# A cross-attention kernel on eight cores: K's first block placed ahead of Q's, a key chunk normalised in halves, output products split into rounded parts

## The chip, the cores and the metric

The kernel runs on the 8 cores of one Trainium2 chip. Each core computes one of the 8 batch elements, and the cores exchange nothing. The metric is the device time in microseconds of the slowest core.

## What is computed

One layer of cross-attention with layer norm on the keys' side. Per core: x is 112 x 512, the context 375 x 512, four weight matrices 512 x 512, 16 heads of 32 columns.

```python
a = _layer_norm(audio_kv, ln_gamma, ln_beta)
Q = (hidden_states @ Wq.T).reshape(B, Tt, HEADS, HEAD_DIM).transpose(0, 2, 1, 3)
K = (a @ Wk.T).reshape(B, Ta, HEADS, HEAD_DIM).transpose(0, 2, 1, 3)
V = (a @ Wv.T).reshape(B, Ta, HEADS, HEAD_DIM).transpose(0, 2, 1, 3)
scores = jnp.einsum('bhtd,bhsd->bhts', Q, K) * scale
scores = jnp.where(mask, scores, jnp.float32(-jnp.inf))
attn = jax.nn.softmax(scores, axis=-1)
out = jnp.einsum('bhts,bhsd->bhtd', attn, V)
out = out @ Wo.T
return hidden_states + jnp.tanh(gate) * out
```

## The kernel before

Everything is written out by hand: each engine has its own list of instructions, executed in order, and semaphores (`wait_ge`, `then_inc`) tie them together. PE is TensorE, ACT is ScalarE, DVE is VectorE, POOL is GpSimd, SP only issues transfers.

**Tiles.** The 375 keys are three chunks of 128, 128 and 119 rows. The 512 columns of the model are four blocks k of 128, along which the projections are summed. The 16 heads are four quads q of four heads. The output has two halves of 256 columns.

**Precision.** The products with K's and V's weights are made in parts: a matrix is rounded to fp32r (`_hi`), the difference to the fp32 value is the second part (`_lo`), and `part3` adds hi·hi, hi·lo and lo·hi. Each of the three is one product of PE. Q, the scores, P times V and the output product run in fp32, where each product shows as two records in the profile.

**Start.** SP issues the keys (the last chunk in two transfers, 112 rows and 7 rows, L169 and L170), then the weights' blocks, alternating Wk and Wq, then Wv, Wo and x. ACT issues the small table (gamma, beta, gate) and the mask. While these land, PE runs products of zeros (`keep_busy`, L348), 36 ahead of the mask's product (L221) and 28 behind it. DVE takes each chunk's statistics (L508 to L516), POOL the inverse deviation (L625) and a shift (L632); ACT normalises chunks 0 and 1 (L430), DVE chunk 2 (L521) in one instruction. PE transposes each chunk in four blocks (L226), with 12 and 6 fillers between the chunks. When block k of all chunks is transposed, ACT multiplies it with gamma and rounds it (`zt_hi`, L448), and DVE makes the rest (`zt_lo`, L531). POOL rounds all four blocks of Wk (L637), ACT those of Wv (L453), DVE makes the second parts (L536, L540). PE takes Q's block 0 (`project_q(0)`, L213), K's block 0 (`project_k_first`, L234: three products hi·hi, then a wait for `zt_lo`, since the fourth bank still holds transposed keys), Q's block 1, K's block 1 (L203 to L205), Q's blocks 2 and 3, and the rest of K and V.

**Middle.** Per quad: four products of scores (L284), DVE adds the mask and finds the maxima (L555), ACT takes the exponentials (L462), DVE the inverse sums (L561), which POOL spreads (L642). Products of V stand between them on PE. PE transposes P (`transpose_p(q, c)`, L301), DVE and ACT copy it out of PSUM (L566, L468). The transposes of P use few banks in turn, so those of (1, 0) wait for the copy of (0, 0) by DVE.

**Tail.** `times_v(q)` (L329) gives a quad's output, DVE scales it with the inverse sums (`scale_o`, L572) into `ot`. `project_out(half, q)` (L341) is one fp32 product with the 256 columns of Wo's half. Quads 0 and 1 of both halves stand ahead of `times_v(3)`, quads 2 and 3 behind it, the halves in alternation. DVE adds the residual per half (L579), and SP issues the two stores (L175).

Of the kernel before, what the change touches and what calls it, by code (L numbers as in the profile page):

```python
# [5 lines left out]
F32 = mybir.dt.float32  # L6
F32R = mybir.dt.float32r
U8 = mybir.dt.uint8
BF16 = mybir.dt.bfloat16
ALU = mybir.AluOpType  # L10
# [16 lines left out]
def build(nc, x, xT, ctx_in, mask, wqT, wkT, wvT, woT, small, out):  # L27
# [16 lines left out]
    with ExitStack() as stack:  # L44
# [8 lines left out]
        wv, wv_hi, wv_lo = sb("wv", [128, KB, D]), sb("wv_hi", [128, KB, D], F32R), sb("wv_lo", [128, KB, D], F32R)  # L53
        wo = sb("wo", [128, KB, D])

# [34 lines left out]

        ot = sb("ot", [128, Q, T])
        rows = sb("rows", [T, 2, HALF])

# [34 lines left out]
        max_ready, inv_ready, spread_ready = sem("max_ready"), sem("inv_ready"), sem("spread_ready")  # L128
        o_ready, y_ready = sem("o_ready"), sem("y_ready")

        zeros_ready, half_ready, ones_ready = sem("zeros_ready"), sem("half_ready"), sem("ones_ready")
        ident_zero, ident_ready, rstd_ready = sem("ident_zero"), sem("ident_ready"), sem("rstd_ready")
        shift_ready, wkh_pool = sem("shift_ready"), sem("wkh_pool")
        i_done, inv_t_ready = sem("i_done"), sem("inv_t_ready")


        Z_ACT, Z_DVE = (0, 1), (2,)
        PT_BY_ACT = ((0, 1), (1, 1), (2, 0), (2, 2), (3, 1))
        PT_BY_DVE = tuple((q, c) for q in range(Q) for c in range(C) if (q, c) not in PT_BY_ACT)

        def wait_z(eng, c):
            if c in Z_DVE:
                eng.wait_ge(z_dve, Z_DVE.index(c) + 1)
            else:
                eng.wait_ge(z_act, Z_ACT.index(c) + 1)

# [9 lines left out]
        def _(sp):  # L156
# [10 lines left out]
            def load_last_keys():  # L167
                first = 128 * (C - 1)
                sp.dma_start(z[0:EVEN, C - 1, :], ctx_in[first:first + EVEN, :]).then_inc(ctx_loaded[C - 1], DMA)  # L169
                sp.dma_start(z[EVEN:KEYS[C - 1], C - 1, :], ctx_in[first + EVEN:S, :]).then_inc(ctx_loaded[C - 1], DMA)  # L170

# [24 lines left out]
            store(0)  # L196
            store(1)
            sp.wait_ge(out_stored, 2 * DMA)

        @block.tensor  # L200
        def _(pe):
# [21 lines left out]
            def transpose_z(c):  # L223
                wait_z(pe, c)
                for k in range(KB):
                    mm = nc.tensor.transpose(banks[:, Z_BANKS[k], 128 * c:128 * c + KEYS[c]],  # L226
                                             z[0:KEYS[c], c, 128 * k:128 * (k + 1)], ident[0:KEYS[c], 0:KEYS[c]])
                    if c == C - 1:
                        mm.then_inc(z_done, 1)

            def project_k_first():
# [7 lines left out]
                pe.wait_ge(zh_ready[0], 1)  # L239
                pe.wait_ge(wkh_pool, 1)  # L240
                for q in range(Q - 1):
# [91 lines left out]
            def project_out(half, q):  # L333
                if q == 0:

                    wait_pt(pe, Q - 1, 0)
                    pe.wait_ge(wo_loaded[0], DMA)
                if q == 2:
                    pe.wait_ge(wo_loaded[1], DMA)
                pe.wait_ge(o_ready, q + 1)  # L340
                mm = nc.tensor.matmul(banks[0:T, Y_BANKS[half], 0:HALF], ot[:, q, :], wo[:, q, HALF * half:HALF * (half + 1)],  # L341
                                      start=(q == 0), stop=(q == Q - 1))
                if q == Q - 1:
                    mm.then_inc(y_done, 1)

# [12 lines left out]
            keep_busy(FILL)  # L358
            transpose_z(2)
            project_q(0)  # L360
            project_k_first()
            project_q(1)
# [43 lines left out]
            transpose_p(3, 2)  # L406
            project_out(0, 0)
            project_out(1, 0)
            project_out(0, 1)
            project_out(1, 1)  # L410
            times_v(3)
            project_out(0, 2)
            project_out(1, 2)
            project_out(0, 3)
            project_out(1, 3)

        @block.scalar
        def _(act):
# [22 lines left out]
            def copy_q():  # L441
                act.wait_ge(q_done, 1)
                nc.scalar.activation(q_sb[:, :, :], banks[:, Q_BANK, 0:Q * T], ACT.Copy).then_inc(q_ready, 1)

            def high_z(k):
# [25 lines left out]
            def copy_inverses():  # L471
                act.wait_ge(i_done, 1)
                nc.scalar.activation(inv_t[:, :, :], banks[:, INV_BANK, 0:Q * T], ACT.Copy).then_inc(inv_t_ready, 1)

            act.dma_start(small_sb[:, :], small).then_inc(small_loaded, DMA)
            act.dma_start(mask_u8[:, :], mask).then_inc(mask_loaded, DMA)
            gate()
# [3 lines left out]
            normalise_z(0)  # L481
            normalise_z(1)
            for k in range(KB):
                high_z(k)
# [16 lines left out]
            copy_pt(2, 2)  # L501
            copy_pt(3, 1)

        @block.vector
        def _(dve):
# [11 lines left out]

            def normalise_z(c):
                rows_c = slice(0, KEYS[c])
                dve.wait_ge(rstd_ready, c + 1)  # L520
                nc.vector.tensor_scalar(z[rows_c, c, :], z[rows_c, c, :], mv[rows_c, c, 0:1], rstd[rows_c, c:c + 1], ALU.subtract,  # L521
                                        ALU.mult).then_inc(z_dve, 1)

# [10 lines left out]
            def low_wk(k):  # L534
                dve.wait_ge(wkh_pool, k + 1)
                nc.vector.tensor_tensor(wk_lo[:, k, :], wk[:, k, :], wk_hi[:, k, :].bitcast(F32), ALU.subtract).then_inc(wkl_dve, 1)  # L536
# [31 lines left out]
            def scale_o(q):  # L568
# [3 lines left out]
                nc.vector.tensor_tensor(ot[:, q, :], banks[:, AV_BANKS[q], 0:T], inv_t[:, q, :], ALU.mult).then_inc(o_ready, 1)  # L572

            def residual(half):
                if half == 0:
                    dve.wait_ge(x_loaded, DMA)
                    dve.wait_ge(gate_ready, 1)
                dve.wait_ge(y_done, half + 1)
                nc.vector.scalar_tensor_tensor(rows[:, half, :], banks[0:T, Y_BANKS[half], 0:HALF], gate_t[0:T, 0:1], rows[:, half, :],  # L579
                                               ALU.mult, ALU.add).then_inc(y_ready, 1)  # L580
# [5 lines left out]
            low_beta()  # L586
            normalise_z(2)
            for k in range(KB):
# [10 lines left out]
            add_beta_k(3)  # L599
            maxima(1)  # L600
            inverses(0)
            maxima(2)
            inverses(1)
            maxima(3)
            copy_pt(0, 0)
            inverses(2)
# [4 lines left out]
            copy_pt(2, 1)  # L611
            scale_o(0)
            copy_pt(3, 0)
            scale_o(1)
            copy_pt(3, 2)
            scale_o(2)
            scale_o(3)
            residual(0)
# [3 lines left out]
        def _(pool):  # L622
# [12 lines left out]
            def high_wk(k):  # L635
                pool.wait_ge(wk_loaded[k], DMA)
                nc.gpsimd.tensor_scalar(wk_hi[:, k, :], wk[:, k, :], 1.0, 1.0, ALU.mult, ALU.mult).then_inc(wkh_pool, 1)  # L637

            def spread_inverses(q):
                heads = slice(PER_QUAD * q, PER_QUAD * (q + 1))  # L640
# [18 lines left out]
            for k in range(KB):  # L659
                high_wk(k)  # L660
            for q in range(Q):
# [47 lines left out]
```

## Time and profile before

| | |
|---|---|
| time, median of 3 | 51.92 us (51.77 to 53.15) |
| profiled execution | 52.04 us, slowest core 50.2 us |
| PE busy | 45.4 us (90%) |
| DVE, ACT, POOL busy | 27.6, 23.3, 6.7 us |
| chain that ended last | PE 72%, DMA 14%, SP's queue 5% |
| DMA | busy until about 21 us, 5.72 MB |

The profile shows one execution on the slowest core, core 2. Busy time counts instructions; PE's loads of weights overlap its products. The chain of waits goes back from the last instruction to what released it at each step. A row of the timeline has its start, its length, engine, line and operation, and in brackets the idle time ahead of it with what ended it. Rows of equal instructions in a row are merged (x8), and lengths of PE hold some of its pipeline, so two of them overlap: the distance from start to start, or the chain, tells what one costs.

### The profile page before, as it was taken

What the parts mean: (1) busy time and instruction counts of PE and PEld (TensorE: products, weight loads), DVE (VectorE), ACT (ScalarE), POOL (GpSimd) and SP (SyncE); (2) the same over time, 40 slices, a digit from 0 to 9 for tenths busy, and PEclk for the clock granted to TensorE, in tenths of its full rate; (3) what the DMA queues carried; (4) which work ended last, traced back from release to release, by engine and by line L of the source; (5) the groups of instructions that cost most, each with busy time, mean ns of one, the idle gap of its engine ahead of it and who ended that gap; (6) DMA issues with size and microseconds to landing.
All of it is one profiled execution on the core that took longest, in us unless ns stands there. A gap on an engine that the chain in (4) does not pass through costs nothing.

```text
span 50.2 us, 1056 instructions; the slowest of 8 cores (49.4 to 50.2 us)
## 1 busy us (share of the span) xinstructions
PE 45.4 (90%) x407; PEld 36.8 (73%) x407; DVE 27.6 (55%) x76; ACT 23.3 (46%) x57; POOL 6.7 (13%) x22
## 2 busy tenths in 40 slices
PE   2999979979999999999999999999999999999500
PEld 2997759769999999399386482888797878858100
DVE  0005945649993753999887392993633534602600
ACT  0635366086000739019839999299478224000000
POOL 3300484404404000000001002002020000000000
PEclk9999999999999999999999999999999999999998
DMA  0199999999999999600000000000000000000041
GB/s 0 45 302 129 210 313 302 249 331 341 274 308 336 312 284 361 220 18 0 0 0 7 0 7 0 13 0 0 0 0 0 0 13 0 0 0 0 0 131 52
DMA packets 3381, 5.72 MB, mean 114 GB/s; under 512 B 489, under 2 KB 841, under 8 KB 3376
## 3 DMA queue, kind: packets, MB, share of 16 engines
q1 hardware_dynamic: 3230, 5.65, 38.6%
q8 instruction: 3, 0.05, 0.4%
q10 hardware_dynamic: 146, 0.01, 0.2%
q14 instruction: 2, 0.02, 0.1%
HBM read 5.43 MB, written 0.23 MB: 113 GB/s over the span
## 4 chain that ended last, share of the span: by engine, by line
PE 72%; DMA 14%; SPq 5%; issue 1%; DVE 1%; DVEq 1%
DMA wq<-wqT 14%; PE banks L203 11%; PE banks L301 10%; PE banks L204 10%; PE banks L205 10%; PE banks L213 7%; PE banks L284 7%; PE banks L341 6%; PE banks L329 6%; PE banks L234 4%; SPq L165 2%; DVE rows L579 1%; SPq L181 1%; SPq L169 1%; DVEq L44 1%
## 5 line engine op out<-in xcount | busy, mean ns | idle before, releaser
L462 ACT ACTIVATE probs<-probs,nbias 112x375 f32<-112x375 f32 x16 | 9.5, 598 | 3.4 <-DVE nbias L555 3.4
L555 DVE CUSTOM_DVE_ANT_0 probs<-banks,mask_bias 112x375 f32<-112x375 f32 x16 | 7.8, 545 | 2.5 <-PE banks L284 2.5
L348 PE MATMUL banks<-zeros 128*128 128x128 bf16 x82 | 7.1, 261 | 0.9 <-POOL zeros L645 0.9
L348 PEld LDWEIGHTS banks<-zeros 128*128 128x128 bf16 x82 | 6.5, 120 | 1.2 <-POOL zeros L645 0.9
L566 DVE COPY probs_t<-banks 128x448 f32<-128x448 f32 (+1 forms) x7 | 4.4, 624 | 5.1 <-PE banks L301 5.1
L301 PE MATMUL banks<-ident,probs 112*128 112x112 f32 (+1 forms) x48 | 6.2, 262 | 0.0
L301 PEld LDWEIGHTS banks<-ident,probs 112*128 112x128 f32 (+1 forms) x48 | 5.1, 139 | 1.2 <-issue 0.3
L203 PE MATMUL banks<-wv_hi,zt_hi 128*128 128x512 f32 (+1 forms) x12 | 5.4, 448 | 0.0
L508 DVE BATCH_NORM_STATS2 stats<-z 128x6 f32<-128x512 f32 (+1 forms) x3 | 2.1, 691 | 5.0 <-DMA z<-ctx_in 5.0
L205 PE MATMUL banks<-wv_hi,zt_lo 128*128 128x512 f32 (+1 forms) x12 | 4.7, 394 | 0.0
L204 PE MATMUL banks<-wv_lo,zt_hi 128*128 128x512 f32 (+1 forms) x12 | 4.7, 394 | 0.0
L453 ACT ACTIVATE wv_hi<-wv 128x512 fp32r<-128x512 f32 x4 | 2.4, 626 | 4.4 <-DMA wv<-wvT 4.4
L213 PE MATMUL banks<-xt,wq 128*128 128x112 f32 x32 | 4.1, 276 | 0.3 <-DMA wq<-wqT 0.3
L203 PE MATMUL banks<-zt_hi,wk_hi 128*128 128x376 f32 x12 | 4.3, 355 | 0.0
L213 PEld LDWEIGHTS banks<-xt,wq 128*128 128x128 f32 x32 | 3.9, 191 | 0.4 <-issue 0.4
L204 PE MATMUL banks<-zt_lo,wk_hi 128*128 128x376 f32 x12 | 4.0, 334 | 0.0
L205 PE MATMUL banks<-zt_hi,wk_lo 128*128 128x376 f32 x12 | 4.0, 333 | 0.0
L642 POOL COPY row_inv<-inverse 112x128 f32<-112x128 f32 x4 | 1.2, 295 | 20.1 <-DVE inverse L561 20.1
L341 PE MATMUL banks<-wo,ot 128*112 128x256 f32 x16 | 3.9, 385 | 0.0
L468 ACT ACTIVATE probs_t<-banks 128x448 f32<-128x448 f32 (+1 forms) x5 | 2.7, 538 | 2.1 <-PE banks L301 2.1
L284 PE MATMUL banks<-k_sb,q_sb 32*112 32x375 f32 x32 | 3.6, 519 | 0.0
L203 PEld LDWEIGHTS banks<-wv_hi,zt_hi 128*128 128x128 f32 (+1 forms) x12 | 2.2, 186 | 1.8 <-issue 1.6
(56 smaller groups left out, 64.2 us busy)
## 6 DMA issues: line engine op xcount, KB each, us to landing
wk<-wkT SPq DMA_DIRECT2D x4, 256.0 KB, 7.6
wq<-wqT SPq DMA_DIRECT2D x4, 256.0 KB, 7.4
wv<-wvT SPq DMA_DIRECT2D x4, 256.0 KB, 9.1
wo<-woT SPq DMA_DIRECT2D x2, 512.0 KB, 10.7
z<-ctx_in SPq DMA_DIRECT2D x2, 256.0 KB, 3.9
z<-ctx_in SPq DMA_DIRECT2D x1, 224.0 KB
xt<-xT SPq DMA_DIRECT2D x1, 224.0 KB, 6.6
rows<-x SPq DMA_DIRECT2D x1, 224.0 KB, 10.8
```

The source lines that it names most:

```text
L203: nc.tensor.matmul(dst, lhs[0], rhs[0], start=first, stop=False)
L204: nc.tensor.matmul(dst, lhs[0], rhs[1], start=False, stop=False)
L205: return nc.tensor.matmul(dst, lhs[1], rhs[0], start=False, stop=last)
L213: mm = nc.tensor.matmul(banks[:, Q_BANK, T * q:T * (q + 1)], wq[:, k, 128 * q:128 * (q + 1)], xt[:, k, :], start=(k == 0 and q == 0), stop ...
L284: mm = nc.tensor.matmul(banks[0:T, S_BANKS[g], 0:S], q_sb[lanes, q, :], k_sb[lanes, q, :], start=True, stop=True)
L301: mm = nc.tensor.transpose(banks[0:WIDE[c], PT_BANKS[n], T * g:T * (g + 1)], probs[:, h, 128 * c:128 * c + WIDE[c]], ident[0:T, 0:T])
L329: mm = nc.tensor.matmul(banks[HD * g:HD * (g + 1), AV_BANKS[q], 0:T], v[0:WIDE[c], c, HD * h:HD * (h + 1)], probs_t[0:WIDE[c], q, c, T * g ...
L341: mm = nc.tensor.matmul(banks[0:T, Y_BANKS[half], 0:HALF], ot[:, q, :], wo[:, q, HALF * half:HALF * (half + 1)], start=(q == 0), stop=(q = ...
L348: nc.tensor.matmul(banks[:, WARM_BANK, 0:WARM_COLS], zeros[:, 0:128], zeros[:, :], start=True, stop=True)
L462: nc.scalar.activation(probs[:, h, 0:S], probs[:, h, 0:S], ACT.Exp, bias=nbias[:, h:h + 1], scale=-1.0, accum_out=probs[:, h, S:SE]).then_ ...
L555: nc.vector.tensor_tensor_reduce(probs[:, h, 0:S], banks[0:T, S_BANKS[g], 0:S], mask_bias[:, :], -SCALE, -SCALE * LEAST_MAX, ALU.add, ALU. ...
L566: nc.vector.tensor_copy(probs_t[0:WIDE[c], q, c, :], banks[0:WIDE[c], PT_BANKS[n], 0:PER_QUAD * T]).then_inc(pt_dve, 1)
```

## The change

- PE: `project_k_first` now stands ahead of `project_q(0)`. It waits for Wk's rounded block 0 from ACT (`wkh_act`).
- ACT: rounds Wk's block 0 behind `normalise_z(1)`. POOL no longer does, and rounds three blocks of Wo (`wo_hi`) behind Wk's block 3.
- DVE normalises chunk 2 in two halves of 256 columns; PE's transposes of blocks 0 and 1 wait for the first, those of 2 and 3 for the second.
- DVE makes `wo_lo` for quads 0 to 2, each behind a quad's maxima, and splits `ot` of quads 0 to 2 into `ot_hi` and `ot_lo` behind `scale_o`.
- PE: `project_out` of quads 0 to 2 is `part3` with three fp32r products, that of quad 3 stays one fp32 product. The order is now all of half 0 that can be done, then half 1.
- The 7 last key rows are issued by ACT between the small table and the mask, and the second half's store by ACT.

```diff
@@ SP @@
-                sp.dma_start(z[EVEN:KEYS[C - 1], C - 1, :], ctx_in[first + EVEN:S, :]).then_inc(ctx_loaded[C - 1], DMA)
...
-            store(1)
@@ PE @@
             def transpose_z(c):
-                wait_z(pe, c)
+                if c < C - 1:
+                    pe.wait_ge(z_act, c + 1)
                 for k in range(KB):
+                    if c == C - 1 and k % 2 == 0:
+                        pe.wait_ge(z_dve, k // 2 + 1)
...
-                pe.wait_ge(wkh_pool, 1)
+                pe.wait_ge(wkh_act, 1)
...
-                    pe.wait_ge(wo_loaded[0], DMA)
-                if q == 2:
+                cols = slice(HALF * half, HALF * (half + 1))
+                y = banks[0:T, Y_BANKS[half], 0:HALF]
+                if q < Q - 1:
+                    pe.wait_ge(wol_dve, q + 1)
+                    pe.wait_ge(ol_ready, q + 1)
+                    part3(y, (ot_hi[:, q, :], ot_lo[:, q, :]), (wo_hi[:, q, cols], wo_lo[:, q, cols]), q == 0, False)
+                else:
                     pe.wait_ge(wo_loaded[1], DMA)
-                pe.wait_ge(o_ready, q + 1)
-                mm = nc.tensor.matmul(banks[0:T, Y_BANKS[half], 0:HALF], ot[:, q, :], wo[:, q, HALF * half:HALF * (half + 1)],
-                                      start=(q == 0), stop=(q == Q - 1))
-                if q == Q - 1:
-                    mm.then_inc(y_done, 1)
+                    pe.wait_ge(o_ready, Q)
+                    nc.tensor.matmul(y, ot[:, q, :], wo[:, q, cols], start=False, stop=True).then_inc(y_done, 1)
...
             transpose_z(2)
+            project_k_first()
             project_q(0)
-            project_k_first()
             project_q(1)
@@ ACT @@
+            def high_first_wk():
+                act.wait_ge(wk_loaded[0], DMA)
+                nc.scalar.activation(wk_hi[:, 0, :], wk[:, 0, :], ACT.Copy).then_inc(wkh_act, 1)
...
             act.dma_start(small_sb[:, :], small).then_inc(small_loaded, DMA)
+            act.dma_start(z[EVEN:KEYS[C - 1], C - 1, :], ctx_in[128 * (C - 1) + EVEN:S, :]).then_inc(ctx_loaded[C - 1], DMA)
             act.dma_start(mask_u8[:, :], mask).then_inc(mask_loaded, DMA)
...
             normalise_z(1)
+            high_first_wk()
...
             copy_pt(3, 1)
+            store(1)
@@ DVE @@
+            def split_o(q):
+                dve.wait_ge(o_ready, q + 1)
+                nc.vector.tensor_copy(ot_hi[:, q, :], ot[:, q, :]).then_inc(oh_ready, 1)
+                dve.wait_ge(oh_ready, q + 1)
+                nc.vector.tensor_tensor(ot_lo[:, q, :], ot[:, q, :], ot_hi[:, q, :].bitcast(F32), ALU.subtract).then_inc(ol_ready, 1)
+
+            def low_wo(q):
+                dve.wait_ge(woh_pool, q + 1)
+                nc.vector.tensor_tensor(wo_lo[:, q, :], wo[:, q, :], wo_hi[:, q, :].bitcast(F32), ALU.subtract).then_inc(wol_dve, 1)
...
-            normalise_z(2)
+            normalise_last_z(0)
+            normalise_last_z(1)
@@ POOL @@
+            def high_wo(k):
+                pool.wait_ge(wo_loaded[k // 2], DMA)
+                nc.gpsimd.tensor_scalar(wo_hi[:, k, :], wo[:, k, :], 1.0, 1.0, ALU.mult, ALU.mult).then_inc(woh_pool, 1)
...
             for k in range(KB):
-                high_wk(k)
+                if k > 0:
+                    high_wk(k)
+            for k in range(KB - 1):
+                high_wo(k)
```

TensorE's list at the start, from the last fillers on, before the change (z the keys, xt and wq Q's operands, zt and wk K's):

```order
L348 MATMUL banks<-zeros 128x128 x6
L226 MATMUL banks<-ident,z 128x119 x4
L213 MATMUL banks<-xt,wq 128x112 x4
L234 MATMUL banks<-zt_hi,wk_hi 128x376 x4
L234 MATMUL banks<-zt_lo,wk_hi 128x376 x4
L234 MATMUL banks<-zt_hi,wk_lo 128x376 x4
L213 MATMUL banks<-xt,wq 128x112 x4
```

The same place with the change:

```order
L347 MATMUL banks<-zeros 128x128 x6
L223 MATMUL banks<-ident,z 128x119 x4
L231 MATMUL banks<-zt_hi,wk_hi 128x376 x4
L231 MATMUL banks<-zt_lo,wk_hi 128x376 x4
L231 MATMUL banks<-zt_hi,wk_lo 128x376 x4
L207 MATMUL banks<-xt,wq 128x112 x8
```

The twelve products of K's block 0 moved directly behind the transposes, and Q's blocks 0 and 1 stand together behind them.

VectorE's list in the tail before the change, from the copy of (1, 2) of transposed P on:

```order
L566 COPY probs_t<-banks 120x448
L566 COPY probs_t<-banks 128x448
L572 TENSOR_TENSOR ot<-banks,inv_t 128x112
L566 COPY probs_t<-banks 128x448
L572 TENSOR_TENSOR ot<-banks,inv_t 128x112
L566 COPY probs_t<-banks 120x448
L572 TENSOR_TENSOR ot<-banks,inv_t 128x112 x2
L579 SCALAR_TENSOR_TENSOR rows<-banks,gate_t,rows 112x256 x2
```

The same place with the change:

```order
L587 TENSOR_TENSOR ot<-banks,inv_t 128x112
L591 CAST ot_hi<-ot 128x112
L593 TENSOR_TENSOR ot_lo<-ot,ot_hi 128x112
L581 COPY probs_t<-banks 128x448
L587 TENSOR_TENSOR ot<-banks,inv_t 128x112
L591 CAST ot_hi<-ot 128x112
L593 TENSOR_TENSOR ot_lo<-ot,ot_hi 128x112
L581 COPY probs_t<-banks 120x448
L587 TENSOR_TENSOR ot<-banks,inv_t 128x112
L591 CAST ot_hi<-ot 128x112
L593 TENSOR_TENSOR ot_lo<-ot,ot_hi 128x112
L587 TENSOR_TENSOR ot<-banks,inv_t 128x112
```

Behind each of the first three scalings stand two more instructions, ahead of the next copy.

## Rows read from the trace of the kernel before

**Rows 1.** Spans and mean granted clock of the cores, two of eight.
```profile
core 2: 50.2 us, clock 0.995
...
core 4: 49.9 us, clock 1.000
```

**Rows 2.** Timeline, core 2: start us, us, engine line op, [idle before <-releaser].
```profile
8.85 0.85 DVE L521 TENSOR_SCALAR z<-z,mv,rstd 119x512 f32<-119x512 f32 x1 [0.59 <-POOL rstd L625]
...
9.18 0.50 PE L348 MATMUL banks<-zeros 128*128 128x128 bf16 x6
...
9.75 0.63 PE L226 MATMUL banks<-ident,z 119*128 119x119 f32 x4
...
10.18 1.97 ACT L448 ACTIVATE zt_hi<-banks,small_sb 128x375 fp32r<-128x375 f32 x4 [1.76 <-PE banks L226]
...
10.63 1.12 PE L213 MATMUL banks<-xt,wq 128*128 128x112 f32 x8 [0.25 <-DMA wq<-wqT]
10.78 0.61 DVE L531 SCALAR_TENSOR_TENSOR zt_lo<-banks,small_sb,zt_hi 128x375 fp32r<-128x375 f32 x1 [1.09 <-ACT zt_hi L448]
...
14.48 0.42 PE L203 MATMUL banks<-zt_hi,wk_hi 128*128 128x376 f32 x1
```

**Rows 3.** Timeline, core 4, the same stretch.
```profile
9.23 0.66 PE L226 MATMUL banks<-ident,z 128*128 128x128 f32 x4 [0.64 <-ACT z L430]
...
10.06 0.58 PE L226 MATMUL banks<-ident,z 119*128 119x119 f32 x4
...
10.43 1.97 ACT L448 ACTIVATE zt_hi<-banks,small_sb 128x375 fp32r<-128x375 f32 x4 [1.25 <-PE banks L226]
10.47 1.05 PE L213 MATMUL banks<-xt,wq 128*128 128x112 f32 x8
...
14.27 0.42 PE L203 MATMUL banks<-zt_hi,wk_hi 128*128 128x376 f32 x1
```

**Rows 4.** Chain of waits, core 2: start us, us, what; fp32 products.
```profile
16.76 1.77 PE banks L213 x16
...
42.76 1.73 PE banks L341 x8
```

**Rows 5.** Chain of waits, core 2: fp32r at 376, at 512 columns, P transposes.
```profile
20.26 0.17 PE banks L204
...
29.46 0.23 PE banks L204
...
32.34 0.39 PE banks L301 x4
```

**Rows 6.** Timeline, core 2, the tail.
```profile
42.80 0.62 DVE L566 COPY probs_t<-banks 120x448 f32<-120x448 f32 x1 [0.82 <-PE banks L301]
...
45.14 1.98 PE L341 MATMUL banks<-wo,ot 128*112 128x256 f32 x8
45.27 0.27 DVE L572 TENSOR_TENSOR ot<-banks,inv_t 128x112 f32<-128x112 f32 x1 [1.67 <-PE banks L329]
46.82 0.88 DVE L579 SCALAR_TENSOR_TENSOR rows<-banks,gate_t,rows 112x256 f32<-112x256 f32 x2 [1.27 <-PE banks L341]
```

**Rows 7.** Groups by line and form (times, busy us, mean ns | idle), then timeline, core 2.
```profile
L540 DVE TENSOR_TENSOR wv_lo<-wv,wv_hi 128x512 fp32r<-128x512 f32 x4 | 2.7, 687 | 0.5 <-ACT wv_hi L453 0.5
...
28.40 0.55 DVE L555 CUSTOM_DVE_ANT_0 probs<-banks,mask_bias 112x375 f32<-112x375 f32 x1 [1.06 <-PE banks L284]
...
33.39 0.62 DVE L566 COPY probs_t<-banks 128x448 f32<-128x448 f32 x1
...
35.23 0.57 PEld L301 LDWEIGHTS banks<-ident,probs 112*128 112x128 f32 x4
```

**Rows 8.** Timeline, core 2: an issue of ScalarE, fillers ahead and behind the mask.
```profile
0.93 4.02 PE L348 MATMUL banks<-zeros 128*128 128x128 bf16 x36 [0.93 <-POOL zeros L645]
1.15 0.54 ACTq L476 DMA_DIRECT2D mask_u<-mask  x1
...
5.45 1.74 PE L348 MATMUL banks<-zeros 128*128 128x128 bf16 x28
```

More of the change, by code:

```diff
@@ L53, in build @@
         wv, wv_hi, wv_lo = sb("wv", [128, KB, D]), sb("wv_hi", [128, KB, D], F32R), sb("wv_lo", [128, KB, D], F32R)
-        wo = sb("wo", [128, KB, D])
+        wo, wo_hi, wo_lo = sb("wo", [128, KB, D]), sb("wo_hi", [128, KB - 1, D], F32R), sb("wo_lo", [128, KB - 1, D], F32R)
         small_sb = sb("small_sb", [128, 2 * KB + 1])
@@ L91, in build @@
         ot = sb("ot", [128, Q, T])
+        ot_hi, ot_lo = sb("ot_hi", [128, Q - 1, T], F32R), sb("ot_lo", [128, Q - 1, T], F32R)
         rows = sb("rows", [T, 2, HALF])
@@ L128, in build @@
         max_ready, inv_ready, spread_ready = sem("max_ready"), sem("inv_ready"), sem("spread_ready")
-        o_ready, y_ready = sem("o_ready"), sem("y_ready")
+        o_ready, oh_ready, ol_ready, y_ready = sem("o_ready"), sem("oh_ready"), sem("ol_ready"), sem("y_ready")
+        woh_pool, wol_dve = sem("woh_pool"), sem("wol_dve")
         zeros_ready, half_ready, ones_ready = sem("zeros_ready"), sem("half_ready"), sem("ones_ready")
         ident_zero, ident_ready, rstd_ready = sem("ident_zero"), sem("ident_ready"), sem("rstd_ready")
-        shift_ready, wkh_pool = sem("shift_ready"), sem("wkh_pool")
+        shift_ready, wkh_act, wkh_pool = sem("shift_ready"), sem("wkh_act"), sem("wkh_pool")
         i_done, inv_t_ready = sem("i_done"), sem("inv_t_ready")
-        Z_ACT, Z_DVE = (0, 1), (2,)
         PT_BY_ACT = ((0, 1), (1, 1), (2, 0), (2, 2), (3, 1))
         PT_BY_DVE = tuple((q, c) for q in range(Q) for c in range(C) if (q, c) not in PT_BY_ACT)
[L141 to L145, printed above, removed]
         def wait_pt(eng, q, c):
@@ L407, in _ @@
             project_out(0, 0)
+            project_out(0, 1)
             project_out(1, 0)
-            project_out(0, 1)
             project_out(1, 1)
@@ L412, in _ @@
             project_out(0, 2)
+            project_out(0, 3)
             project_out(1, 2)
-            project_out(0, 3)
             project_out(1, 3)
@@ L473, in copy_inverses, with store @@
                 nc.scalar.activation(inv_t[:, :, :], banks[:, INV_BANK, 0:Q * T], ACT.Copy).then_inc(inv_t_ready, 1)
+            def store(half):
+                cols = slice(HALF * half, HALF * (half + 1))
+                act.wait_ge(y_ready, half + 1)
+                act.dma_start(out[:, cols], rows[:, half, :]).then_inc(out_stored, DMA)
             act.dma_start(small_sb[:, :], small).then_inc(small_loaded, DMA)
+            act.dma_start(z[EVEN:KEYS[C - 1], C - 1, :], ctx_in[128 * (C - 1) + EVEN:S, :]).then_inc(ctx_loaded[C - 1], DMA)
             act.dma_start(mask_u8[:, :], mask).then_inc(mask_loaded, DMA)
@@ L516, in variance, with normalise_last_z @@
                 nc.vector.tensor_scalar(var_eps[0:KEYS[c], c:c + 1], mv[0:KEYS[c], c, 1:2], EPS, None, ALU.add).then_inc(var_ready, 1)
[L518 to L522, printed above, removed]
+            def normalise_last_z(half):
+                c = C - 1
+                rows_c, cols = slice(0, KEYS[c]), slice(HALF * half, HALF * (half + 1))
+                dve.wait_ge(rstd_ready, C)
+                nc.vector.tensor_scalar(z[rows_c, c, cols], z[rows_c, c, cols], mv[rows_c, c, 0:1], rstd[rows_c, c:c + 1],
+                                        ALU.subtract, ALU.mult).then_inc(z_dve, 1)
             def low_beta():
@@ L534, in low_wk @@
             def low_wk(k):
-                dve.wait_ge(wkh_pool, k + 1)
+                if k == 0:
+                    dve.wait_ge(wkh_act, 1)
+                else:
+                    dve.wait_ge(wkh_pool, k)
                 nc.vector.tensor_tensor(wk_lo[:, k, :], wk[:, k, :], wk_hi[:, k, :].bitcast(F32), ALU.subtract).then_inc(wkl_dve, 1)
@@ L600, in _ @@
             maxima(1)
+            low_wo(0)
             inverses(0)
             maxima(2)
+            low_wo(1)
             inverses(1)
             maxima(3)
+            low_wo(2)
             copy_pt(0, 0)
@@ L612, in _ @@
             scale_o(0)
+            split_o(0)
             copy_pt(3, 0)
             scale_o(1)
+            split_o(1)
             copy_pt(3, 2)
             scale_o(2)
+            split_o(2)
             scale_o(3)
```

## The prediction

> **What bounds the kernel now.** I read the spans of the cores first [rows 1]. The profiled execution took 52.04 us; its slowest core, core 2, spans 50.2, so 1.84 us lie around the span. It stands 0.12 above the median of the three runs (51.92). Core 4 follows at 49.9, the other six lie below. The page's chain of waits is mostly TensorE (PE) on core 2, and what precedes it is the landing of wq. So the question is when PE gets its first real products, what it then executes, and what follows it.
>
> The timeline of core 2's start [rows 2] shows: DVE normalises key chunk 2 from 8.85 to 9.70, PE transposes it at 9.75, ACT rounds the first block (zt_hi) at 10.18, and PE starts Q's block 0 at 10.63, 0.25 late by wq. K's stage of block 1 (L203) begins at 14.48, 3.85 later. Core 4 [rows 3] is another case: its chunk 1 came late from ACT (PE idle 0.64 before the transposes at 9.23), the fillers fill the time to the transposes of chunk 2 at 10.06, and Q's block 0 starts at 10.47 without a wait, L203 at 14.27, 3.80 later. From the start of Q's block 0 to the end of the span it is 39.57 us on core 2 and 39.43 on core 4. PE is packed on both from there on, and a core's span is its start plus about 39.5. Cores 1, 3, 5 and 7 are built as core 4 is, cores 0 and 6 wait for the normalisation.
>
> **Change, part 1: K's block 0 ahead of Q's.** Q's block 0 needs only wq and xt. K's needs zt_hi, then for its fourth product zt_lo. On core 4 zt_hi of block 0 ends at about 10.43 + 0.58 = 11.01 (four in 1.97, each 0.58 long with some overlap) [rows 3]. PE begins K at about 11.05, against 10.47 for Q before. It has no other work in between: in the old order Q's block 0 (16 of these records took 1.77, so 8 take 0.88) covered just this time [rows 4]. Then three products at 0.17 each, to 11.56; DVE's zt_lo runs 11.04 to 11.65 (0.61, as [rows 2]), PE goes on at 11.69; nine products at 0.17 to 13.22; Q's blocks 0 and 1, 1.77, to 14.99. Before, L203 stood at 14.27. **Core 4 loses 0.72.** The same on cores 1, 3, 5, 7.
>
> **Part 2: halves of the last chunk.** On core 2 a half of 256 columns should take about 0.49: the residual, also 256 columns wide, took 0.88 for two with overlap [rows 6], and half of 0.85 is the lower bound, 0.43. Half 0 is ready at 9.34, but the six fillers hold PE until about 9.50 [rows 2]. The first transposes come at 9.50 instead of 9.75, zt_hi at 9.93, ends 10.51, K starts at 10.55. Adding the same lengths: 11.06, zt_lo ready 11.14, on from 11.18, 12.71, and L203 at 14.48, where it was. **Core 2 gains 0.25 by halves and 0.25 by no longer waiting for wq, and loses both.** The second half is ready at about 9.80, when PE has done two transposes. On core 4 halves bring nothing: PE arrives at chunk 2 at 10.06, long after the values. Cores 0 and 6 waited for DVE as core 2 did; they start earlier than cores 2 and 4 before and after.
>
> **Part 3: Wk's block 0 on ACT.** 0.6 us, placed behind ACT's chunks. It ends before ACT has a transposed block on both cores (on core 4 chunk 1 is done at 9.18 and zt_hi starts at 10.43, 1.25 free) [rows 3]. Nothing, unless wk's block lands after 9.8, behind blocks that were there for Q before. POOL loses one conversion and gets three of Wo, which DVE reads only in its idle times of the middle.
>
> **Part 4: output products in parts.** Before, the four products ahead of the last times_v are eight records and take 1.73 [rows 4]. Each half of the output had two more fp32 products behind it. Now three fp32r products replace one fp32 product for q 0 to 2. Their price is in no row at 256 columns. At 376 columns one takes 0.17, at 512 it takes 0.23 [rows 5]; by the straight line 256 gives 0.114, and I take 0.117. Bounds: 0.097, the spacing of the densest pairs of load and product (four P transposes in 0.39), and 0.17, the row of 376. First stretch: 12 x 0.117 = 1.40, gain 0.33. In the second stretch the last record of half 1 started 7 x 0.216 = 1.51 after the first. Now: half 0's q 2 takes 0.35, then q 3 waits for ot of q 3. Scale_o began 0.13 after PE's first record and takes 0.27 [rows 6]: ready at 0.44 with 0.04 for the signal, so PE waits 0.09. Then 0.43, 0.35, and one record 0.22: last record at 1.44. Gain 0.07. Half 0 is complete at 0.87 instead of 1.30, but its residual ends first in either case; residual(1) sets the end, and it was bound by the last product and by residual(0) about equally. **Gain of the tail 0.40.** Storing half 1 from ACT spares it the place behind the first store's issue, and an issue on ACT took 0.54 at worst [rows 8]: both are small and of opposite sign, zero.
>
> **Part 5: new work on DVE.** Each low_wo is 0.69, as wv_lo [rows 7]. The first two stand in DVE idle times of 1.06. The third delays copy_pt(0,0), which ran 33.39 to 34.01, to 34.70; its reader, the transposes of (1,0) into the same bank, loads at 35.23: 0.53 to spare. Without that cover 0.69 would go to PE. Split_o adds two operations of at most 0.27 and two signals, 0.6, and stands in idle times of 0.82 before the copies of the tail [rows 6]; ot_lo of q 1 is ready at about 42.58, needed at 43.3; that of q 2 about 44.2, needed at 44.9. Nothing on the path.
>
> **Part 6: ACT's queue.** Issuing seven key rows ahead of the mask delays the mask by one issue, 0.4 to 0.54 [rows 8]. On core 2 the mask's product then runs at about 5.4 instead of 5.03, and the fillers end later, but the first transposes wait for ACT's chunk 0 anyway. Chunk 2 may land up to some tenths earlier on cores 0, 2 and 6, as 14 KB leave SP's queue; on core 2 the fillers hide that. Zero.
>
> **The sum.** Core 4: 49.9 + 0.72 - 0.40 = 50.22. Core 2: 50.2 + 0.00 - 0.40 = 49.80. The slowest core changes, and the time is 50.22 + 1.84 = 52.06. As core 4's late chunk is the latest of eight draws, and the median lay 0.12 under this execution, I say **52.0**: no change.
>
> **Rivals.**
> *The early start counts (chance 0.22).* If chunk 1 is late on no core, the slowest is one like core 2: 49.8 + 1.84 = 51.64. For it: core 2 was not late where core 4 was [rows 2, 3], and nothing but the arrival of the keys sets them apart. Against: five of eight cores were late here.
> *Parts cheaper and the start even (0.10).* At 0.097 a product the tail gains 0.24 more in the first stretch and 0.06 in the second, 51.3 with the rival above; under 50.9 if also the start is gained by 0.4 or more, by an earlier chunk 2.
> *Weight loads are not hidden (0.04), slower.* Place: the 18 new products with 256 columns. If a load stands beside its product in series, each costs 0.097 + 0.114 = 0.21: first stretch 2.53 instead of 1.40, second 0.47 longer (3 x 0.21 + 0.43 + 3 x 0.21 + 0.22 = 1.91 for 1.44), together 1.6 over my sum, 53.7. It decides from 0.144 a product on (18 of them and 0.65 of fp32 are then the old 1.73 + 1.51), where the tail's gain is gone. Against: at 376 columns the spacing is 0.17, which is the streaming alone [rows 5].
> The Trainium skill, TensorE: Matmul & The Clock Gate, Part 3, says that a weight load overlaps running products only where the row groups differ, and its Part 2 gives a load as columns / 1.2 GHz, an estimate of 0.093 us for 112. By that rule the new products would be serial. The trace disagrees with it.
> *TensorE stays at its low clock (0.07), slower.* Place: the warm-up. 36 fillers took 4.02 us, 0.112 each, at 1.2 GHz; the 28 behind the mask's product took 1.74, 0.062 each, at 2.4 GHz [rows 8]. The mask later by 0.5 lengthens the idle time just ahead of the rise. If the 28 stay at 0.112 they take 3.1; less the idle time behind them this is about 1, with the later fillers up to 2: 53 to 54. It decides when the rise comes after about 7 us.
> *My sum (0.57).*
>
> **Numbers.** 52.0; the range goes from 51.2 (cheap parts with the early start, 51.34, and a little of chunk 2's earlier landing) to 52.9 (parts at 0.17: 0.64 more in the first stretch, 0.23 in the second). About 2% is what a measurement of this kernel can tell from no change: faster by over 2% is under 50.88, slower over 52.96. Faster 0.08, same 0.79, slower 0.13.
>
> **What would show it.** Right: on most cores an idle PE of 0.5 to 0.6 us between the transposes of chunk 2 and the first K product, ended by zt_hi, with project_q behind at no wait; core 4's kind the slowest; 12 products in about 1.40; PE waiting about 0.1 for ot of q 3; residual(1) about 0.4 earlier relative to the start of K's block 1. Wrong: an idle PE near 0.2 there; a spacing of the fp32r products over 0.15; transposes of (1,0) waiting for copy_pt(0,0); a wait for wol or ol; a filler spacing of 0.11 behind the mask.

## The result and the profile after

The changed kernel takes **54.73 us** (median of 4 runs, 54.02 to 55.35), the kernel before beside it on the same chip 52.34 (4 runs, 51.77 to 53.15). The ratio is 1.0435, with a 95% interval of 1.0335 to 1.0536: slower, outside the predicted range of 51.2 to 52.9. The profiled execution took 54.2 us. Executions in which the cores of a die ran at a granted clock near 0.86 are left out below, and of the others a ratio takes only those within 1.5% of its kernel's fastest, so that some experiments have no interval.

The core spans, of after; in the profiled execution of before the slowest were 50.2 and 49.9 [rows 1]:

```profile
core 0: 49.9 us, clock 0.995
core 1: 52.1 us, clock 1.000
core 2: 50.1 us, clock 0.993
core 3: 52.1 us, clock 0.992
core 4: 49.9 us, clock 1.000
core 5: 50.3 us, clock 1.000
core 6: 49.0 us, clock 0.990
core 7: 52.4 us, clock 0.965
```

Five cores end where the prediction put them, at most at 50.3. Cores 1, 3 and 7 are another population, 1.8 to 2.1 later, on both dies. Timeline of core 1's start, of after (to compare with [rows 8] and, from the transposes on, [rows 3]):

```profile
1.17 0.67 ACTq L484 DMA_DIRECT2D z<-ctx_in  x1
...
1.86 0.24 ACTq L485 DMA_DIRECT2D mask_u<-mask  x1
...
5.06 0.20 ACT L434 ACTIVATE gate_t<-small_sb 128x1 f32<-128x1 f32 x1 [1.65 <-DMA small_sb<-small]
...
5.90 0.52 ACT L420 ACTIVATE mask_row<-mask_u 1x375 bf16<-1x375 uint8 x1 [0.54 <-DMA mask_u<-mask]
...
6.57 0.53 PE L215 MATMUL banks<-mask_row,ones 1*112 1x375 bf16 x1 [1.61 <-ACT mask_row L420]
...
7.03 3.09 PE L347 MATMUL banks<-zeros 128*128 128x128 bf16 x28
...
11.85 0.58 PE L223 MATMUL banks<-ident,z 119*128 119x119 f32 x4
...
12.22 1.96 ACT L451 ACTIVATE zt_hi<-banks,small_sb 128x375 fp32r<-128x375 f32 x4 [2.68 <-PE banks L223]
...
13.05 0.94 PE L231 MATMUL banks<-zt_hi,wk_hi 128*128 128x376 f32 x4 [0.63 <-ACT zt_hi L451]
```

The seven key rows now take ACT's queue from 1.17 on, and the mask, issued at 1.15 before, is issued at 1.86. Its row is ready only at 6.42, PE idles 1.61, and then the **28 fillers take 3.09 us, 0.11 each, where they took 1.74 to 2.11 over the cores before** (2.09 on this one): the spacing of the 1.2 GHz level. The stage of K starts at 13.05. The same views of core 5:

```profile
5.65 0.52 ACT L420 ACTIVATE mask_row<-mask_u 1x375 bf16<-1x375 uint8 x1 [1.20 <-DMA mask_u<-mask]
...
6.31 0.33 PE L215 MATMUL banks<-mask_row,ones 1*112 1x375 bf16 x1 [1.48 <-ACT mask_row L420]
...
6.58 1.74 PE L347 MATMUL banks<-zeros 128*128 128x128 bf16 x28
...
11.24 0.94 PE L231 MATMUL banks<-zt_hi,wk_hi 128*128 128x376 f32 x4 [0.62 <-ACT zt_hi L451]
```

Core 5 is an experiment that the execution makes by itself. It waits nearly as long (1.48 beside 1.61), but its mask product is short, 0.33 instead of 0.53, and its fillers run at 2.4 GHz. The clock had risen there ahead of the wait: the 36 fillers in front of it took 3.90 us, those of cores 1 and 3 4.02, as at the low clock throughout. Core 3 is the other case:

```profile
6.29 0.53 PE L215 MATMUL banks<-mask_row,ones 1*112 1x375 bf16 x1 [1.34 <-ACT mask_row L420]
6.75 3.17 PE L347 MATMUL banks<-zeros 128*128 128x128 bf16 x28
...
13.08 0.95 PE L231 MATMUL banks<-zt_hi,wk_hi 128*128 128x376 f32 x4 [0.63 <-ACT zt_hi L451]
```

Its mask product starts 0.02 ahead of core 5's and takes 0.53, its fillers 3.17, and K stands 1.84 behind core 5's. So it is not the wait that costs 1.8 us but the clock behind it. Windows of core 7, of after (us, busy time and count of PE, PEld, DVE, ACT, POOL, then the granted clock, DMA share, GB/s):

```profile
5.00:7.00 2.00, 0.17 (x1) 0.12 (x1) 1.86 (x7) 0.64 (x3) 0.93 (x3) 1.00 0.92 257
7.00:9.00 2.00, 2.00 (x25) 1.91 (x25) 1.36 (x6) 1.80 (x4) 1.21 (x3) 0.68 1.11 290
9.00:11.00 2.00, 2.00 (x17) 1.94 (x16) 0.15 (x1) 0.60 (x2) 0.00 (x0) 0.50 0.98 274
```

The clock granted falls to 0.50, which is 1.2 GHz, behind an idle of 2.13 us. The Trainium skill, TensorE: Matmul & The Clock Gate, Part 1, says that the engine's default state is the throttled one and that activity releases it. The trace agrees: the first fillers of every core take 0.112 each, and 0.062 comes only behind them.

### The profile page after: what moved, and what is told of

Its sections match the earlier page's. It is cut to its first block, busy times and chain, and to the rows that moved or that the text cites. A ratio compares the mean times of both kernels' runs of the same rounds, so it can differ in the third digit from the quotient of the medians.

```text
span 52.4 us, 1085 instructions; the slowest of 8 cores (49.0 to 52.4 us)
## 1 busy us (share of the span) xinstructions
PE 45.9 (88%) x413; PEld 38.2 (73%) x413; DVE 30.6 (58%) x86; ACT 23.7 (45%) x58; POOL 8.0 (15%) x24
## 4 chain that ended last, share of the span: by engine, by line
PE 80%; DMA 8%; ACT 2%; ACTq 2%; issue 1%; DVE 1%
PE banks L197 13%; PE banks L198 11%; PE banks L199 11%; PE banks L298 10%; DMA mask_u<-mask 8%; PE banks L347 7%; PE banks L207 7%; PE banks L281 6%; PE banks L326 5%; PE banks L231 4%; PE banks L223 3%; PE banks L343 2%; ACTq L484 1%; ACT zt_hi L451 1%; ACT mask_row L420 1%
## 5 line engine op out<-in xcount | busy, mean ns | idle before, releaser
L347 PE MATMUL banks<-zeros 128*128 128x128 bf16 x82 | 8.1, 283 | 0.9 <-POOL zeros L681 0.9
L347 PEld LDWEIGHTS banks<-zeros 128*128 128x128 bf16 x82 | 7.6, 134 | 1.2 <-POOL zeros L681 0.9
L543 DVE SCALAR_TENSOR_TENSOR zt_lo<-banks,small_sb,zt_hi 128x375 fp32r<-128x375 f32 x4 | 2.4, 599 | 4.0 <-ACT zt_hi L451 4.0
L560 DVE TENSOR_SCALAR k_sb<-banks 128x375 f32<-128x375 f32 x4 | 2.3, 608 | 3.2 <-PE banks L199 3.2
```

Of the source, the lines that this page charges most:

```text
L347: nc.tensor.matmul(banks[:, WARM_BANK, 0:WARM_COLS], zeros[:, 0:128], zeros[:, :], start=True, stop=True)
```

## The experiments

The theory: a late mask leaves PE idle while its clock is to rise, and the clock costs the time. The rivals: the late mask's wait alone, or K ahead of Q. All edits are made to the changed kernel, unless it is said.

**1. The mask's place in the queue.**

```
e1_mask_first          +act.dma_start(mask_u8, mask)      # ahead of the 7 rows
                        act.dma_start(z[EVEN:...])
                       -act.dma_start(mask_u8, mask)
e2_rows_on_sp          the 7 rows issued by SP again, as before
e3_rows_alone          the kernel before, 7 rows moved to ACT ahead of the mask
e16_changed_again      no edit
```

> The changed kernel with one thing undone: ScalarE issues the mask ahead of the seven key rows again. Theory A (the late mask leaves TensorE idle at 5 to 7 us, and on the cores where it idles over 1 us the 28 fillers behind it run at the low clock): mask_row starts by 4.5 us on every core, the idle time ahead of the mask's product is under 0.4, the 28 fillers take at most 2.1, the first K product starts at 9.9 to 11.1 on all cores, and the time falls from 54.7 to about 51.9, 0.98 to 1.00 of the kernel before. Theory B (the loss comes from the rest of the change: K ahead of Q, the rounding of Wk on ScalarE, the parts): it stays at 1.02 or more.

> The changed kernel with the seven key rows back in SP's queue. Theory A: as with the mask first, 0.98 to 1.00 of the kernel before; the statistics of chunk 2 on the cores where its landing is waited for begin up to 0.4 us later than with the rows on ScalarE's queue (the gain of the move is this only). Theory B: 1.02 or more.

> The kernel before with one part of the change alone: the seven key rows issued by ScalarE between the small table and the mask. Theory A: mask_row at 5 to 6.2 us on several cores, fillers behind the mask's product at 0.11 each on them, and 1.03 to 1.06 of the kernel before, in spite of every product being the old one. Theory B: within 1% of the kernel before.

> The changed kernel on the same chip as e13 to e15: 1.03 to 1.05 of the kernel before as first measured, the cores with an idle time over 1.3 us ahead of the mask's product being the longest, those of them that show the 28 fillers at over 2.6 us ending about 1.5 to 2 us behind those with 1.74.

Against the kernel before: e1 1.0026 (0.9922 to 1.0131), e2 1.0200 (1.0066 to 1.0333), e3 1.0249 (1.0048 to 1.0450), e16 1.0420 (1.0323 to 1.0516). One pair of lines exchanged (e1) takes the loss away within its interval, which rests on the three lowest of its nine executions, and the same line put into the kernel before (e3) gives 2.5%, from two executions. In e1 the mask's row starts between 3.90 and 4.62 on all cores, all 28 fillers take 1.74, and no span is over 50.3. Two of its cores waited longer than was said (0.64, with 0.4 as the limit), both with a product of 0.33. In its other executions single cores did reach 51.2 to 52.3; over all nine its median is 53.1, beside 52.65 of the kernel before in the same job and 54.7 of the changed kernel. So the order of the two transfers is most of the loss, about 1.6 of 2.1 to 2.4 us, and a part of the hazard stays. In e3, core 3, timeline of PE:

```profile
6.66 0.53 PE L220 MATMUL banks<-mask_row,ones 1*112 1x375 bf16 x1 [1.70 <-ACT mask_row L420]
7.11 3.17 PE L347 MATMUL banks<-zeros 128*128 128x128 bf16 x28
10.07 1.06 PE L225 MATMUL banks<-ident,z 128*128 128x128 f32 x4
```

By the ratios e2 did not return as far as e1. Over all executions counted the two are closer, 53.5 beside 53.1: e1 had three without a late core, e2 none in four. Core 1 of e2:

```profile
4.75 0.20 ACT L435 ACTIVATE gate_t<-small_sb 128x1 f32<-128x1 f32 x1 [1.67 <-DMA small_sb<-small]
...
4.96 0.50 ACT L421 ACTIVATE mask_row<-mask_u 1x375 bf16<-1x375 uint8 x1
...
5.60 0.53 PE L216 MATMUL banks<-mask_row,ones 1*112 1x375 bf16 x1 [0.65 <-ACT mask_row L421]
6.06 3.17 PE L348 MATMUL banks<-zeros 128*128 128x128 bf16 x28
```

Here the mask's row did not wait for the mask. ScalarE's list has two instructions on the small table ahead of it, and the small table landed at 4.73. So a second transfer can hold the mask's product, the hazard is in the kernel before too, and the moved rows make it more common: in the three profiles with the rows ahead of the mask 9 of 24 cores fell, in the eight others with fillers behind the product 6 of 64. e16 repeats the changed kernel's loss, on cores 0, 2 and 5 this time; its core 3 waited 1.52 with a product of 0.33, kept 1.74, and spans 50.3. Which core falls changes from one execution to the next.

**2. The fillers or the mask out of the way.**

```
e4_fill_ahead           keep_busy(WARM_UP)
                       +keep_busy(WARM_ON)
                        spread_mask()
                       -keep_busy(WARM_ON)
e9_late_mask_off_path   keep_busy(WARM_UP + WARM_ON)
                        transposes of chunk 0, the next 12 fillers
                       +spread_mask()
                        ACT: copy_mask() behind normalise_z(1)
```

> The changed kernel, mask still late, but all 64 fillers ahead of the mask's product, so that TensorE is busy while the mask lands. It tells the wait for the mask from the clock. If the clock is the larger part (A1): the fillers end at about 6.7 to 7.1 at 0.06 each for the last 28, the mask's product follows at once, no core shows fillers at 0.11 after 5.5 us, and the time is 0.98 to 1.005 of the kernel before. If the late mask by itself sets the end (A2, by the copy of the mask ahead of the normalisations on ScalarE): the time stays above 1.02, with the normalisation of chunk 0 at 7.3 or later and the transposes behind it.

> The changed kernel with its issue order kept (seven key rows ahead of the mask, so the mask lands late), K ahead of Q kept, and the mask made harmless: all 64 fillers in one row, the mask's product behind the next 12 fillers, its copy behind the normalisations. Theory A (the late mask is the loss, through TensorE's idle time and clock): mask_row as late as in the changed kernel, 5 to 6.2 us on some cores, yet no group of fillers behind 5.5 us at 0.11 each, first K product at 10 to 11.2 on all cores, 0.98 to 1.005 of the kernel before. Theory B (rest of the change): 1.03 or more.

Neither has an interval; one execution of each counts, 53.18 for e4 and 52.49 for e9, beside medians of 52.65 and 52.73 of the kernel before. What their profiles show: all 64 fillers in a row take 5.0 to 6.5 us, and on no core do the fillers and transposes behind them run at the low clock, with the mask's row as late as 5.75 in e4 and 5.64 in e9. Core 7 of e9:

```profile
0.93 5.01 PE L347 MATMUL banks<-zeros 128*128 128x128 bf16 x64 [0.93 <-POOL zeros L681]
...
5.54 0.52 ACT L420 ACTIVATE mask_row<-mask_u 1x375 bf16<-1x375 uint8 x1 [0.49 <-DMA mask_u<-mask]
...
7.81 0.63 PE L223 MATMUL banks<-ident,z 128*128 128x128 f32 x4 [1.87 <-ACT z L429]
```

PE then idles 1.87 and its transposes still take 0.63, not 1.06 as in e3: an idle time of this length behind the rise cost no clock. In e4 ACT's copy of the mask bias still stands ahead of the normalisation, and the spans are 49.9 to 51.3. Its longest core, core 6:

```profile
0.93 6.54 PE L347 MATMUL banks<-zeros 128*128 128x128 bf16 x64 [0.93 <-POOL zeros L681]
...
4.95 0.52 ACT L420 ACTIVATE mask_row<-mask_u 1x375 bf16<-1x375 uint8 x1 [0.18 <-DMA mask_u<-mask]
...
7.40 0.36 PE L215 MATMUL banks<-mask_row,ones 1*112 1x375 bf16 x1
```

The row is ready at 5.47 and the product starts at 7.40, behind the fillers: it is the fillers that hold the copy there, not the mask. So e4 does not price the wait. Core 5 of the changed kernel gives an idea of it: with a wait of 1.48 and no fall it spans 50.3, beside 49.0 to 50.1 on the cores that waited under 0.8.

The strongest run for the theory is e14 of part 3: the whole change is in it, K ahead of Q too, and only the mask is issued first and taken off the path, with the fillers in one row. Its ratio is 1.0051 (0.9999 to 1.0103), where e16, the changed kernel in the same job, has 1.0420; their medians are 52.42 and 54.59.

**3. K ahead of Q.**

```
e5_q_first              e1 with   +project_q(0)
                                   project_k_first()
                                  -project_q(0)
e8, e12                 the kernel before with project_k_first() ahead
e14_off_path_k_first    e13 (below) with project_k_first() ahead
```

> Mask issued first as in e1_mask_first, and Q's block 0 back ahead of K's. If the new order costs what the profile of the changed kernel shows (TensorE idle 0.6 us on a transposed block waiting for zt_hi): Q starts 0.04 behind the start of zt_hi on every core where wq is there, K's block 1 comes 3.8 later, 0.5 to 0.6 us less than in e1_mask_first, and the time is 0.98 to 0.99 of the kernel before. If wq's landing takes the gain on the slowest core (rival): within 0.5% of e1_mask_first.

> The kernel before with one part alone: K's block 0 ahead of Q's, rounded on GpSimd as before. Prediction's part 1: the first K product starts 0.83 behind the start of zt_hi, K's block 1 about 0.7 later than before on cores that did not wait for wq, and 1.008 to 1.015 of the kernel before. If the early start of K's chain pays (rival): 1.00 or less.

> The same kernel as e8_k_first_alone, the kernel before with K's block 0 ahead of Q's alone: 35.6 to 35.7 from K's block 1 to the end, K's block 1 at 14.0 to 14.6 instead of 13.7 to 14.5 where no mask is late: 1.008 to 1.015.

> As e13 with only K's block 0 moved ahead of Q's. Prediction's part 1 (TensorE waits 0.6 for zt_hi with nothing to do, 0.1 for zt_lo): K's block 1 0.6 to 0.7 later for the same start of the transposes of chunk 2, 0.010 to 0.015 above e13. If the order costs nothing: equal to e13.

e5, e8 and e12 gave no interval (e5's executions took 52.31 to 52.81; two of its cores met a late mask and low-clock fillers). e14 and e13 differ in nothing but this order, and no core fell in either profile. Their ratios, 1.0051 and 0.9947, differ by 0.0104 or 0.54 us, but both are taken by way of the kernel before, of which only 7 executions counted. Taken against each other, ten executions of each, the medians are 52.42 and 51.53: **the order costs 0.89 us**, and the two sets do not overlap (51.20 to 51.97, 52.09 to 52.59). e14's core 0 first, then e13's core 3:

```profile
10.69 1.97 ACT L451 ACTIVATE zt_hi<-banks,small_sb 128x375 fp32r<-128x375 f32 x4
...
11.52 0.94 PE L231 MATMUL banks<-zt_hi,wk_hi 128*128 128x376 f32 x4 [0.63 <-ACT zt_hi L451]
...
15.39 0.42 PE L197 MATMUL banks<-zt_hi,wk_hi 128*128 128x376 f32 x1
```

```profile
10.39 1.97 ACT L451 ACTIVATE zt_hi<-banks,small_sb 128x375 fp32r<-128x375 f32 x4
10.43 1.05 PE L207 MATMUL banks<-xt,wq 128*128 128x112 f32 x8
...
11.25 0.94 PE L231 MATMUL banks<-zt_hi,wk_hi 128*128 128x376 f32 x4
...
14.23 0.42 PE L197 MATMUL banks<-zt_hi,wk_hi 128*128 128x376 f32 x1
```

PE's first real product comes 0.83 behind the start of zt_hi instead of 0.04, with the idle 0.63 that Q's block 0 used to cover. From the start of zt_hi to K's block 1 it is 4.70 instead of 3.84: 0.86 in the trace, beside 0.89 in the times.

**4. The tail alone, and the parts put together.**

```
e7, e11                 the kernel before with the output products in parts
                        and the second store from ACT
e6, e10, e13            e1's queue, Q first, the mask off the path as in e9,
                        halves and parts kept
e15_off_path_alone      the kernel before with the mask off the path only
```

> The kernel before with part 4 alone: output products in parts, Wo's rounding and the split of ot, the second store from ScalarE. The prediction's tail, 0.40 us (0.117 a product): 0.992 of the kernel before. The profile of the changed kernel has K's block 1 to the end of the span at 35.1 to 35.2 where it was 35.6 to 35.7, which gives 0.5 us, 0.990. If parts gain nothing: 1.00, and 35.7 from K's block 1 to the end.

> The same kernel as e7_tail_alone, the kernel before with the output products in parts alone. 35.2 instead of 35.65 us from K's block 1 to the end gives 0.990; the start is that of the kernel before, so single cores with a late mask can add up to 1.5 us in some executions: 0.985 to 1.00.

> As e5_q_first, and nothing ahead of the transposes waits for the mask any more: all 64 fillers in one row, the mask's product behind the next 12 fillers, its copy behind the normalisations. If a late mask is what spreads the times: the highest of the times falls (no run above 1.02 of the lowest), the median is 0.975 to 0.985 of the kernel before. If 64 fillers in one row with an idle stretch behind them bring what e4_fill_ahead showed in its unprofiled executions (57 us): it comes out far slower, 1.05 or more, and the clock's rows should show where.

> The same kernel as e6_mask_off_path: mask issued first and off the path, Q ahead of K, the parts and the halves. From the profiled execution (51.8, K's block 1 to the end 35.1 to 35.2): 0.975 to 0.99 of the kernel before.

> Mask issued first and off the path, Q ahead of K, with the halves and the output products in parts (the kernel of e6 and e10, which had no interval). If the late mask and K's place are what the change loses, and the parts gain 0.5 us: 0.975 to 0.99 of the kernel before, K's block 1 to the end 35.1 to 35.2, no fillers at 0.11 behind 5.5 us.

> The kernel before with the mask off the path alone (fillers in one row, mask's product behind the next 12, copy behind the normalisations). If the kernel before already loses by a late mask in some executions: 0.985 to 0.998 of it, with less spread; e13 below it by the parts, 0.5 us, 0.01. If not: 1.00.

e7, e11, e6 and e10 gave no interval (lowest 52.65, 51.12, 51.42, 51.24; the profiles of e7 and e11 have one core each with a late row and fillers of 3.17). From the start of K's block 1 to the end of the span it is 35.6 to 35.75 us on the cores of the kernels with the old tail and 35.1 to 35.25 on most with the new one, e7 and e11 among them. Core by core, before against after (core 1: 35.60 and 35.10, core 2: 35.74 and 35.23; core 4 gains 0.40, all others 0.48 to 0.52), **the tail gains 0.50**. e13 is **0.9947** (0.9893 to 1.0002), 51.2 to 52.0 us in ten executions, and its spans are 48.9 to 49.4; e15 is 1.0015 (0.9983 to 1.0047), 51.8 to 52.1 in eight. By the ratios e13 gains 0.35 us over it, by the medians (51.53 and 52.03) 0.50, as much as the tail. With this the parts add up: e14 lies 0.39 above e15, for 0.86 less 0.50, and e16 lies 2.17 above e14, for the mask.

Of the 24 executions of the kernel before in this job 7 took 51.4 to 52.1, and 17 took 52.5 to 53.3, each of the 17 with one to three cores at 50.7 to 51.5 of span and the others at 50.3 or less. That fits a late row with a late clock on these cores, which e13 and e15 never showed. No profile of before was taken in such an execution, so it is not shown in it; e7 and e11, which start as before does, each show one such core, with fillers of 3.17 and a span of 50.8. Counted over all, the medians are 52.9 for before, 52.0 for e15 and 51.5 for e13.

## Why the prediction failed

**Part 6, the step that failed.** It saw the mask go behind one issue and priced that at 0.4 to 0.54, hidden by the wait for chunk 0: "Zero". Three things in it were wrong. The issue took 0.67 (0.59 the least). The landing moved by far more: the mask's row started at 4.12 to 6.17 over the eight cores, against 3.48 to 4.38 before, on four of them 1.25 to 1.79 behind the latest of before. And the price was taken from the wait alone, which chunk 0 hides, when the speed of the 28 fillers behind the product depends on the clock. What the runs showed in place of zero is about 1.8 us on each core that falls (K on core 3 against core 5), and 2.17 us in the time (e16 against e14). The mask was not the only late one: ScalarE's list has gate and beta ahead of the row, and on cores 1, 3 and 7 the small table let them start only at 5.06, 4.97 and 4.82, with 3.27 to 4.18 before; the mask held ScalarE another 0.36 to 1.05. The **low-clock rival** had the mechanism, its place, the fillers at about 3.1 and a sum of 53 to 54, still under the 54.73 measured; I gave it 0.07, since it was judged by a delay of 0.5. On the three cores that fell the mask's product stood 1.26 to 1.80 behind the 5.03 of core 2 before.

**Part 1, right in its mechanism, 0.72 said and 0.86 measured.** PE idles 0.50 to 0.63 on every core ahead of K's first product, ended by zt_hi. The undersized term is the start of that product, 0.83 behind the start of zt_hi where the sum had 0.62 (11.05 less 10.43). On core 4 K's block 1 comes 4.69 behind zt_hi, before 3.84; timed alone, with e14 against e13, it is 0.89.

**Part 2, right in its lengths.** The halves take 0.74 together. On cores 0 and 2 PE still waited for the first one (0.55 and 0.85, chunk 2 having landed late), and core 2's K's block 1 starts at 14.85 where 14.48 was said. No run has the halves alone, so what they gain stays open.

**Part 3, right.** ACT's rounding of Wk's block 0 ended at 9.54 on core 1 and 9.09 on core 5, 2.7 and 1.3 ahead of zt_hi.

**Part 4, right in sign, 0.40 said and 0.50 measured.** Timeline of core 1's tail, of after, and its residuals before:

```profile
45.23 0.28 PE L198 MATMUL banks<-wo_lo,ot_hi 128*112 128x256 f32 x1
...
45.35 0.28 PE L199 MATMUL banks<-wo_hi,ot_lo 128*112 128x256 f32 x1
...
45.47 0.28 PE L197 MATMUL banks<-wo_hi,ot_hi 128*112 128x256 f32 x1
...
49.20 0.35 SPq L170 DMA_DIRECT2D out<-rows  x1
49.38 0.48 DVE L604 SCALAR_TENSOR_TENSOR rows<-banks,gate_t,rows 112x256 f32<-112x256 f32 x1 [0.20 <-PE banks L343]
49.89 0.34 ACTq L481 DMA_DIRECT2D out<-rows  x1
```

```profile
46.32 0.88 DVE L579 SCALAR_TENSOR_TENSOR rows<-banks,gate_t,rows 112x256 f32<-112x256 f32 x2 [1.27 <-PE banks L341]
```

A product of 256 columns starts every 0.117 to 0.12, as taken, so the loads are hidden and the rival of serial weight loads is out. The first stretch takes 1.58 (45.04 to 46.62) where 1.40 was said: the last product is not covered by a next one, as times_v starts 0.21 behind it. It took 1.82 before, so it gains 0.24 instead of 0.33. The second stretch, from first to last record, takes 1.62 beside 1.60 before, where 1.44 beside 1.51 was said; residual(1) still starts 0.05 earlier, since it no longer stands right behind residual(0). The missed term is the store: from residual(1)'s start to the end of the span it is 2.72, against 2.86 on the same core before (46.72 to 49.58), 0.14 for a second store that no longer stands behind the first one on SP. I had called this zero. It has to be read on one core, as the even cores take up to 0.14 more in either kernel. The last 0.07 lies between K's block 1 and the first output product (28.12 before, 28.05 after).

**Part 5, right.** The casts take 0.22 and the subtractions 0.28, and nothing on PE waits for them or for the parts of Wo.

By the corrected terms a core without a clock fall keeps its place: it pays 0.86 at the start and gains 0.50 at the end, so core 4 as it was before would end at 50.26, and the slowest core without a fall, core 5, ends at 50.3. The other 2 us are cores 1, 3 and 7.

## What to carry to other kernels

Work placed ahead of the rise of TensorE's clock should depend on no transfer: put the fillers in one row first, and the small product that waits for a DMA behind them. When a transfer is moved into a queue, list what is issued behind it and find for each reader how late it may be, and what its engine's own list has ahead of the reader; then ask of an idle time on TensorE which clock it had before. With eight cores the time is that of the unluckiest: in the 24 executions of the kernel before only 23 of 192 cores were late, and they spoiled 17 executions.

## What was not expected of the hardware

- **Idle and the rise.** In all profiles with fillers behind the mask's product, every core whose product still took about 0.53 and that had idled 0.25 us or more ahead of it ran its 28 fillers in 3.09 to 3.17 (13 of 13 cores, in both orders of K and Q). Cores with that product and an idle time of at most 0.20 took 1.74 to 2.26. Cores with a product of 0.33 kept 1.74 with up to 1.52 of idle time; two with 2.1 fell later, to 2.63 and 2.71. In the 7 profiles with the 64 fillers in one row, none of 56 cores fell. So what tells the cores that waited apart is whether the clock had risen by the time of the product. It was observed, and the length of the idle time was not varied by itself.
- **The granted clock can miss it.** Core 1's record stands at 1.00 throughout, with fillers at 0.11:

```profile
7.00:9.00 2.00, 2.00 (x20) 1.98 (x20) 1.33 (x6) 1.87 (x4) 1.44 (x4) 1.00 1.03 287
```

  The duration of one kind of product is the safer reading.
- **A transfer of 375 bytes can take 4.3 us** from its issue at the start, when all cores load. The mask on core 7, issued behind 14 KB, and the small table of 4.5 KB on core 1 of e2, the first in its queue, in their chains of waits (start us, us):

```profile
1.86 4.29 DMA mask_u<-mask
```

```profile
0.73 4.00 DMA small_sb<-small
```
